# The inverse root of the feed-forward's variance, by one power on GpSimd instead of logarithm, exponential and a Newton step

**Profiler page.** How to read it: one execution, slowest core, us unless ns; L and a number is a source line. 1 busy time by engine, 2 the same in 40 slices (tenths; PEclk the granted TensorE clock), 3 DMA queues, 4 the chain that set the end, 5 groups by cost and what they waited for, 6 DMA issues and landing times.

```text
span 420.9 us, 11663 instructions; the slowest of 8 cores (414.8 to 420.9 us)
## 1 busy us (share of the span) xinstructions
PE 392.7 (93%) x4185; PEld 276.6 (66%) x4185; DVE 324.2 (77%) x782; ACT 303.6 (72%) x690; POOL 288.5 (69%) x279
## 2 busy tenths in 40 slices
PE   7983889999999999999999999999999999997985
PEld 3641345766767677776777777776777767676863
DVE  3794669869778796968878796967879796997543
ACT  3538455668788696968879696878869696866765
POOL 8685697967595957758595957759595866895000
PEclk9696889999999999999999999999999999998999
DMA  5894051351835517373436445092551505143200
GB/s 100 212 291 135 0 100 32 71 102 19 223 64 106 118 30 129 127 148 81 72 58 195 84 119 102 14 237 41 114 120 35 103 2 101 23 81 66 37 2 19
DMA packets 94062, 39.08 MB, mean 93 GB/s; under 512 B 82104, under 2 KB 92086, under 8 KB 93238
## 3 DMA queue, kind: packets, MB, share of 16 engines
q1 hardware_dynamic: 93574, 37.82, 41.4%
q10 hardware_dynamic: 432, 0.52, 1.0%
HBM read 18.21 MB, written 0.20 MB: 44 GB/s over the span
## 4 chain that ended last, share of the span: by engine, by line
PE 78%; DVE 7%; ACT 3%; issue 2%; DVEq 0%; ACTq 0%
PE bank L908 22%; PE bank L918 17%; PE pm_a L997 8%; PE bank L976 8%; PE bank L961 8%; PE pm_a L1026 5%; PE pm_b L1043 4%; PE bank L944 2%; PE pm_b L1026 2%; DVE rot_sin L1513 1%; PE pm_a L1003 1%; PE pm_b L1014 1%; DVE rot L1501 1%; PE pm_b L1009 1%; ACT squares L1241 1%
## 5 line engine op out<-in xcount | busy, mean ns | idle before, releaser
L1807 POOL TENSOR_TENSOR rot<-rot,rot_sin 128x512 f32<-128x512 f32 x76 | 95.9, 1275 | 63.8 <-DVE rot_sin L1513 63.8
L908 PE MATMUL bank<-wqkv,xs 128*128 128x512 f32 x228 | 119.4, 614 | 4.6 <-DVE rot_sin L1513 3.4
L1825 POOL TENSOR_TENSOR rot<-rot,root 128x512 f32<-128x512 f32 x76 | 76.9, 1042 | 14.9 <-DVE root L1547 14.9
L1818 POOL TENSOR_TENSOR squares<-squares 128x512 f32<-128x512 f32 x76 | 76.2, 1003 | 8.0 <-ACT squares L1241 5.0
L1501 DVE TENSOR_TENSOR rot<-bank,table 128x512 f32<-128x512 f32 x76 | 50.7, 686 | 38.9 <-ACT squares L1241 38.7
L1513 DVE TENSOR_TENSOR rot_sin<-bank,table 128x256 f32<-128x256 f32 x152 | 56.6, 415 | 0.5
L918 PEld LDWEIGHTS bank<-square,probs 128*128 128x128 f32 x304 | 34.1, 141 | 30.6 <-issue 22.1
L1241 ACT ACTIVATE squares<-bank 128x512 f32<-128x512 f32 x76 | 43.0, 590 | 9.2 <-PE bank L908 8.9
L918 PE MATMUL bank<-square,probs 128*128 128x128 f32 x304 | 47.4, 279 | 1.9 <-ACT probs L1260 0.6
L908 PEld LDWEIGHTS bank<-wqkv,xs 128*128 128x128 f32 x228 | 36.5, 196 | 15.5 <-issue 7.2
L918 PE MATMUL bank<-square,rot 128*128 128x128 f32 x304 | 44.5, 279 | 0.0
(11 more groups left out here) (148 smaller groups left out, 694.4 us busy)
## 6 DMA issues: line engine op xcount, KB each, us to landing
vwin<-vtok SPq DMA_DIRECT2D x114, 128.0 KB, 3.0
wqkv<-in_wqkv SPq DMA_DIRECT2D x6, 1536.0 KB, 8.3
vwin<-vtok SPq DMA_DIRECT2D x76, 64.0 KB, 2.2
wo<-in_wo SPq DMA_DIRECT2D x6, 512.0 KB, 4.4
w<-in_w SPq DMA_DIRECT2D x6, 341.0 KB, 3.6
scales<-in_scales SPq DMA_DIRECT2D x1, 768.0 KB
w<-in_w SPq DMA_DIRECT2D x12, 64.0 KB
x<-in_x SPq DMA_DIRECT2D x4, 128.0 KB, 5.6
```

Of the source, the lines that this page charges most:

```text
L908: pe.matmul(dst, xs1[:, n % 2, :], wqkv[:, layer % 2, k * INNER + c * 512:k * INNER + (c + 1) * 512], start=True, stop=True).then_inc(S[f" ...
L1807: pool.tensor_tensor(r, r, rot_sin[:, k, heads_of(half), :, :].rearrange("p h a d -> p (h a d)"), ALU.add)\
L1818: pool.tensor_tensor(kept_part, kept_part, added_part, ALU.add).then_inc(S[f"{use}_folded"], 1)
L1825: pool.tensor_tensor(r, r, bcast(root[:, n % 2, heads], 2, DH), ALU.mult)\
```

**Starting point.**

| what | value |
|---|---|
| time, median of 3 runs | 420.95 us (419.27 to 422.75) |
| the profiled execution, its own time | 422.69 us |
| its span on core 6, the slowest (the others 414.8 to 418.1) | 420.9 us |
| TensorE (PE) busy | 392.7 us, 93% |
| VectorE (DVE) busy | 324.2 us, 77% |
| ScalarE (ACT) busy | 303.6 us, 72% |
| GpSimd (POOL) busy | 288.5 us, 69% |
| chain of work that ended last | PE 78%, DVE 7%, ACT 3%, issue 2% |
| mean granted clock of TensorE, core 6 | 0.971 (the others 0.982 to 0.987) |

**Task.**

```python
# six layers, x is (2, 1024, 128), float32
for i in range(DEPTH):
    x = attn_layer(shift_tokens(x), Wqkv[i], q_scale[i], k_scale[i], Wo[i]) + x
    x = ffn_layer(shift_tokens(x), ln_g[i], ln_b[i], W1[i], b1[i], W2[i], b2[i]) + x

def l2norm(t):                       # q and k, per head of 64
    return t / jnp.maximum(jnp.linalg.norm(t, axis=-1, keepdims=True), 1e-12)

def attn_layer(x, Wqkv, qs, ksc, Wo):
    q, k, v = ...                    # x @ Wqkv, 16 heads of 64
    q = l2norm(q) * qs
    k = l2norm(k) * ksc
    ...                              # rotary tables on q and k
    out = local_attention(q, k, v)   # windows of 32, each with the one before
    return out.transpose(0, 2, 1, 3).reshape(b, n, INNER) @ Wo

def ffn_layer(x, g, bln, W1, b1, W2, b2):
    mu = x.mean(-1, keepdims=True)
    var = ((x - mu) ** 2).mean(-1, keepdims=True)
    xn = (x - mu) / jnp.sqrt(var + 1e-05) * g + bln
    hg = xn @ W1 + b1
    a, gate = jnp.split(hg, 2, -1)
    return a * jax.nn.gelu(gate, approximate=False) @ W2 + b2
```

**Change tried.** The two ScalarE functions and the Newton step of VectorE go. GpSimd raises the variance (epsilon already added) to the power of a column that holds -0.5, and TensorE waits for that instead. The new instruction stands at one place in GpSimd's order in the loop, and at two places behind it. The table loads of ScalarE and the roots of q and k stay as they were.

```diff
--- before.py
+++ after.py
@@ -715,7 +715,7 @@
         ss, ss_clamped, ss_log = sb("ss", [P, QK_ROOTS]), sb("ss_clamped", [P, QK_ROOTS]), sb("ss_log", [P, QK_ROOTS])
         root = sb("root", [P, 2, QK_ROOTS])
         root_step = sb("root_step", [P, QK_ROOTS])
-        variance, var_log, ff_root, ff_step = (sb(x, [P, 1]) for x in ("variance", "var_log", "ff_root", "ff_step"))
+        variance, ff_root, minus_half = (sb(x, [P, 1]) for x in ("variance", "ff_root", "minus_half"))
         rot = sb("rot", [P, 2, 2, HEADS, 2, DH // 2])
         rot_sin = sb("rot_sin", [P, 2, HEADS, 2, DH // 2])
         qT = sb("qT", [P, 2, FT, P])
@@ -746,10 +746,10 @@
             "q_proj k_proj v_proj qT_done kT_done scores_done pT_done attended aT_done wo_done "
             "center_done var_done rstd_spread up_done down_done "
             "staged1 qT_copied kT_copied kT_copied_dve halo_carried q_squared k_squared v_copied exped pT_copied attnT_copied "
-            "staged2 xc_squared xn2_ready gelued ss_logged rooted var_logged ff_rooted "
-            "tabled q_turned0 q_turned1 k_turned0 k_turned1 q_summed k_summed clamped polished var_kept ff_polished "
+            "staged2 xc_squared xn2_ready gelued ss_logged rooted ff_rooted "
+            "tabled q_turned0 q_turned1 k_turned0 k_turned1 q_summed k_summed clamped polished var_kept "
             "maxed max_taken summed inverted weighted residual1 hatted gated x_ready "
-            "last_squared last_rooted last_inverted last_scaled last_turned last_kept "
+            "half_set last_squared last_rooted last_inverted last_scaled last_turned last_kept "
             "q_folded k_folded q_added q_scaled k_added k_scaled"
         ).split()
         y = sb("y", [P, GRID, P])
@@ -1010,7 +1010,7 @@
 
             def spread_rstd(n):
 
-                pe.wait_ge(S["ff_polished"], 3 * (n - HALO + 1))
+                pe.wait_ge(S["ff_rooted"], n - HALO + 1)
                 pe.matmul(p_spread, ff_root[:, :].broadcast_to([P, P]), ident,
                           start=True, stop=True).then_inc(S["rstd_spread"], 1)
 
@@ -1325,17 +1325,6 @@
                     act.wait_ge(S["k_scaled"], 2 * (n - 1))
                 act.activation(root[:, n % 2, :], ss_log[:, :], ACT.Exp, scale=-0.5).then_inc(S["rooted"], 1)
 
-            def ff_log(n):
-                act.wait_ge(S["var_kept"], n - HALO + 1)
-                act.activation(var_log[:, :], variance[:, :], ACT.Ln).then_inc(S["var_logged"], 1)
-
-            def ff_find_root(n):
-
-                act.wait_ge(S["var_logged"], n - HALO + 1)
-                if feeds(n - 1):
-                    act.wait_ge(S["rstd_spread"], n - HALO)
-                act.activation(ff_root[:, :], var_log[:, :], ACT.Exp, scale=-0.5).then_inc(S["ff_rooted"], 1)
-
             def ff_gelu(n, t):
                 f, layer = n - HALO, layer_of(n)
                 act.wait_ge(S["up_done"], 3 * f + t + 1)
@@ -1404,8 +1393,6 @@
                 copy_k(m - 1, 0)
                 ff_square(m - 2)
                 copy_q(m - 1, 0)
-                ff_log(m - 2)
-                ff_find_root(m - 2)
                 square(m, 0, "q", 0)
                 load_gelu()
                 ff_affine(m - 2)
@@ -1443,9 +1430,7 @@
             copy_v(BLOCKS - 1, 0)
             exp(BLOCKS - 2, 1)
             copy_probs(BLOCKS - 2, 0)
-            ff_log(BLOCKS - 3)
             copy_probs(BLOCKS - 2, 1)
-            ff_find_root(BLOCKS - 3)
             copy_v(BLOCKS - 1, 1)
             load_gelu()
             ff_affine(BLOCKS - 3)
@@ -1463,8 +1448,6 @@
             stage2(BLOCKS - 2)
             ff_square(BLOCKS - 2)
             copy_probs(BLOCKS - 1, 0)
-            ff_log(BLOCKS - 2)
-            ff_find_root(BLOCKS - 2)
             exp(BLOCKS - 1, 1)
             load_gelu()
             ff_affine(BLOCKS - 2)
@@ -1477,8 +1460,6 @@
             load_exp(BLOCKS - 2)
             stage2(BLOCKS - 1)
             ff_square(BLOCKS - 1)
-            ff_log(BLOCKS - 1)
-            ff_find_root(BLOCKS - 1)
             load_gelu()
             ff_affine(BLOCKS - 1)
             ff_gelu(BLOCKS - 1, 0)
@@ -1557,13 +1538,8 @@
                 f = n - HALO
                 dve.wait_ge(S["var_done"], f + 1)
                 if feeds(n - 1):
-                    dve.wait_ge(S["ff_polished"], 3 * f)
+                    dve.wait_ge(S["ff_rooted"], f)
                 dve.tensor_scalar(variance[:, :], p_var, 1e-5, None, ALU.add).then_inc(S["var_kept"], 1)
-
-            def ff_polish(n):
-                f = n - HALO
-                dve.wait_ge(S["ff_rooted"], f + 1)
-                newton(ff_root[:, :], variance[:, :], ff_step[:, :], "ff_polished", 3 * f)
 
             def largest(n, half):
                 dve.wait_ge(S["scores_done"], 2 * n + half + 1)
@@ -1702,7 +1678,6 @@
                 copy_k2(m - 1, 0)
                 turn_sin(m, 1, "k", 0)
                 ff_variance(m - 2)
-                ff_polish(m - 2)
                 copy_k2(m - 1, 1)
                 ff_norm(m - 2)
                 turn_cos(m, 0, "q", 0)
@@ -1746,7 +1721,6 @@
             polish(BLOCKS - 1)
             ff_variance(BLOCKS - 3)
             sums(BLOCKS - 2)
-            ff_polish(BLOCKS - 3)
             invert(BLOCKS - 2)
             weigh(BLOCKS - 2, 0)
             ff_norm(BLOCKS - 3)
@@ -1763,7 +1737,6 @@
             largest(BLOCKS - 1, 1)
             take_max(BLOCKS - 1, 1)
             ff_variance(BLOCKS - 2)
-            ff_polish(BLOCKS - 2)
             ff_norm(BLOCKS - 2)
             sums(BLOCKS - 1)
             invert(BLOCKS - 1)
@@ -1775,7 +1748,6 @@
             residual2(BLOCKS - 2)
             residual1(BLOCKS - 1)
             ff_variance(BLOCKS - 1)
-            ff_polish(BLOCKS - 1)
             ff_norm(BLOCKS - 1)
             ff_gate(BLOCKS - 1, 0)
             ff_gate(BLOCKS - 1, 1)
@@ -1817,6 +1789,14 @@
                         pool.wait_ge(S[f"{use}_folded"], 2 * n + 1)
                     pool.tensor_tensor(kept_part, kept_part, added_part, ALU.add).then_inc(S[f"{use}_folded"], 1)
 
+            def ff_find_root(n):
+                f = n - HALO
+                pool.wait_ge(S["var_kept"], f + 1)
+                if feeds(n - 1):
+                    pool.wait_ge(S["rstd_spread"], f)
+                pool.tensor_tensor(ff_root[:, :], variance[:, :], minus_half[:, :], ALU.pow)\
+                    .then_inc(S["ff_rooted"], 1)
+
             def scale(n, k, use, half):
                 pool.wait_ge(S[f"{use}_added"], 2 * n + half + 1)
                 pool.wait_ge(S["polished"], 3 * (n + 1))
@@ -1825,7 +1805,9 @@
                 pool.tensor_tensor(r, r, bcast(root[:, n % 2, heads], 2, DH), ALU.mult)\
                     .then_inc(S[f"{use}_scaled"], 1)
 
+            pool.memset(minus_half[:, :], -0.5).then_inc(S["half_set"], 1)
             pool.wait_ge(S["tables_loaded"], 16 * weights.TABLES)
+            pool.wait_ge(S["half_set"], 1)
             tables(0)
             tables(1)
             fold(0, 0, "q")
@@ -1862,6 +1844,7 @@
                 scale(m - 1, 1, "k", 0)
                 scale(m - 1, 1, "k", 1)
                 fold(m, 1, "k")
+                ff_find_root(m - 2)
                 add(m, 0, "q", 0)
             fold(BLOCKS - 2, 0, "q")
             add(BLOCKS - 2, 1, "k", 0)
@@ -1878,10 +1861,13 @@
             add(BLOCKS - 1, 1, "k", 0)
             add(BLOCKS - 1, 0, "q", 1)
             add(BLOCKS - 1, 1, "k", 1)
+            ff_find_root(BLOCKS - 3)
             scale(BLOCKS - 1, 0, "q", 0)
             scale(BLOCKS - 1, 1, "k", 0)
             scale(BLOCKS - 1, 0, "q", 1)
             scale(BLOCKS - 1, 1, "k", 1)
+            ff_find_root(BLOCKS - 2)
+            ff_find_root(BLOCKS - 1)
 
 
 # ---- launch: the host lays the inputs out, in the types they come in ----
```

**Estimate beforehand.** It took TensorE, 93% busy, to set the loop's pace, and the root to be on the path behind the loop. The sum was 420.95 - 1.9 - 0.4 and a little for the clock: 418.3 us, between 414.5 and 429.

**Outcome.** The kernel now needs 1.1% less time.

The changed kernel takes 415.71 us (median of 7 runs, 414.52 to 417.44), against 420.89 us for the kernel before (median of 7 runs, 419.27 to 422.75). The ratio is 0.9891, with a 95% interval from 0.9858 to 0.9923. So it is 5.2 us faster by the medians, 4.6 us by the ratio, and between 3.2 and 6.0 us by the interval. The profiled execution has spans of 410.6 to 413.5 us on the eight cores, where before they were 414.8 to 420.9 us.

The account below looks back on a forecast made before the run.

Parts of the forecast that it names:

- this wait: Behind the loop, block 16: TensorE waits 1.94 us for slow Newton instructions beside GpSimd's scaling; the power ahead saves about 1.9 us.
- the shorter chain from variance to spread: Last block: 1.05 us from variance to root lie bare before the spread; a power of 0.5 us returns some 0.4 us.
- The price of the power: GpSimd's power of one element a partition, priced by no row: estimated at 0.4 to 1.0 us.
- the strongest way to the other side: Power as a long software routine, 2 us each: 15 loop steps wait 0.8 us more, about 431 us; no own chance.
- off the path; I give the loop nothing for it: Loop: five freed instructions relieve ScalarE and VectorE of about 1 us a step, counted as no gain.
- a little: Behind the loop: some time at a lower clock may go with block 16's wait; no separate figure given.
- a gain of over 1%: Whole kernel: faster by over 1%, chance 0.16, against 0.58 for within 1% and 0.26 for slower by over 1%.

**Why the prediction came out right, and where its sum fell short.**

**The main cause.** The largest part of the gain (420.89 to 415.71 us) comes from one place behind the loop, the feed-forward of block 16, the first of the last three blocks, ahead of the matmul by which TensorE spreads the root (the spread). The prediction said that TensorE waits there for VectorE's slow Newton instructions, and that the power ends this wait. These are rows of the kernel before:

```profile
380.96 4.04 POOL L1825 TENSOR_TENSOR rot<-rot,root 128x512 f32<-128x512 f32 x4 [0.65 <-DVE root L1547]
...
383.05 0.96 DVE L1544 SCALAR_TENSOR_TENSOR ff_step<-ff_step,variance 128x1 f32<-128x1 f32 x1
...
384.05 0.96 DVE L1547 SCALAR_TENSOR_TENSOR ff_root<-ff_step,ff_root 128x1 f32<-128x1 f32 x1
...
385.07 0.49 PE L1014 MATMUL pm_b<-square,ff_root 128*128 128x128 f32 x2 [1.94 <-DVE ff_root L1547]
```

VectorE's three Newton instructions took 1.02, 0.96 and 0.96 us there instead of 0.16 us each, because GpSimd's four scalings of 128x512 ran beside them, and TensorE waited 1.94 us for the root. With the power used at this block alone the kernel took 416.86 us against 420.5 for the kernel before beside it, and the time from the spread of block 15 to that of block 16 fell from 28.50 to 26.49 us on all cores. With the power everywhere else and the Newton step at this block it stayed at 28.44 us, and the kernel took 417.77 us.

**It is the overlap that holds VectorE up.** With no power at all, but with the scalings made to wait for the root, the Newton instructions took 0.16 us each, and the time from the spread of block 15 to that of block 16 was 26.48 us. With the power moved behind the scalings this time was 28.93 us. The prediction named this wait, its length and its end, and it named GpSimd's scaling beside it. It forecast 1.9 us; the trace gave 2.06 us up to this spread, and 0.18 us from it to the next.

The Trainium skill, in "SBUF — State Buffer", section "Who interferes with whom", says that a VectorE instruction with two SBUF inputs contends with a GpSimd instruction that reads SBUF, and that the port pair which the two share is an exclusive lock. The traces agree: the held instructions have two inputs in SBUF, and each ended within 0.05 us of the end of a scaling, while the reduction of the row sums, with one input, took 1.22 us beside the first scaling and 1.22 us where no scaling ran beside it.

**The last block.** The prediction gave the shorter chain from variance to spread 0.4 us in the last block. The variance started at 409.92 and the spread at 411.18 before, 1.26 us apart; in the changed kernel these are 402.87 and 403.71, 0.84 us apart: 0.42 us. But these 0.42 us only came through to the end because ScalarE was relieved as well. With the power in place and ScalarE made to take Ln and Exp all the same, the spread came 0.42 us earlier, yet the normalised values then waited for ScalarE's table, and the time from the spread of block 17 to the end fell by only 0.16 us (21.65 to 21.49). With ScalarE relieved it is 20.90 us.

**The price of the power.** It was estimated at 0.4 to 1.0 us, since no row priced it, and is 0.55 us in all 18 instances. In the step of the loop read above the root is ready at 240.78 us, 0.57 us before TensorE loads it. So the strongest way to the other side, a power of some 2 us that makes each step wait, did not come about.

**The step that missed: "off the path; I give the loop nothing for it".** The prediction counted the Ln and Exp of ScalarE as work beside the path, worth nothing. They stood ahead of the Gelu table load of 1.28 us, and that load ended after the normalised values were ready, so that ScalarE's affine (the layer norm's scale and shift) started late. These are rows of the kernel before, in the loop:

```profile
243.72 1.28 ACT L1310 ACT_TABLE_LOAD   x1
...
244.58 0.29 DVE L1616 TENSOR_TENSOR xhat<-xc,pm_b 128x128 f32<-128x128 f32 x1
...
245.02 0.49 ACT L1306 ACTIVATE xn<-xhat,cols 128x128 f32<-128x128 f32 x1
```

The values are ready at 244.87 and the affine starts at 245.02, when the table is in. TensorE's first up-projection waits for the affine. In the chain of work that ended last it has this piece before the change, and then the one after it:

```profile
245.56 0.71 PE pm_a L1026 x4
```

```profile
205.59 0.64 PE pm_a L1026 x4
```

That is 0.07 of the 0.08 us that a step gained. Over 14 steps it is 0.8 us, with the 0.28 us of one slower step already taken off. With ScalarE made to take Ln and Exp again, for nothing, and the root still from the power, a step was back at 18.77 us, the time from the spread of block 17 to that of block 18 was 11.50 us instead of 11.15, and the end came 9.98 us behind that last spread instead of 9.74. From the first spread to the end that kernel took 323.1 us, the changed one 321.7, the one before 325.5. So of the 3.8 us some 1.5 came from ScalarE, and these were left out of the sum. An engine that is 72% busy can still end last at one place in each step.

The Trainium skill, in "ScalarE: Activation LUTs", section "What ACT_TABLE_LOAD costs", gives about 1283 ns for the load, and the traces have the same, 1.28 us. The page adds a drain of about 1380 ns to each switch; in the rows above the load ends at 245.00 and the next function starts at 245.02, and the measurement decides.

**What stays open: the clock.** The traces account for 2.06 + 0.18 + 0.77 + 0.8 = 3.8 us on a core whose clock did not fall. The medians moved by 5.2 us, and the ratio of the runs says 4.6 us, with an interval from 3.2 to 6.0. In the profiled execution before, three of the eight cores ran at the lower of TensorE's two clock levels (1.2 instead of 2.4 GHz) for some time soon after the wait, which cost each of them 1.65 us (14.20 instead of 12.55 us from the spread of block 16 to that of block 17). These rows are two stretches of core 3 (busy times of the engines, then the granted clock, the DMA share and GB/s):

```profile
382.00:385.00 3.00, 3.00 (x16) 3.00 (x17) 0.89 (x3) 2.18 (x5) 0.00 (x0) 0.57 0.77 137
385.00:390.00 5.00, 4.75 (x61) 4.21 (x60) 2.99 (x7) 3.01 (x6) 0.00 (x0) 0.92 0.43 76
```

A mean of 0.57 over 3 us and of 0.92 over 5 us makes 3.4 us at half clock. In the changed kernel no core does this. But with the Newton step put back at block 16 alone, and with the power behind the scalings, waits of 1.94 and 2.43 us were followed by no such fall on any of the eight cores profiled. So the wait alone does not bring it about each time.

The spans that were noted for all cores of every run narrow the rest down. The mean core took 416.4 us before (25 runs) and 412.1 us in the changed kernel (7 runs), 4.3 us less, so 0.5 us is left for the clock and for the time ahead of the first spread together. But the kernel with the Newton step put back at block 16, in which the wait stands as before, has no less left: its mean core took 413.8 us (10 runs), 2.6 us less, of which its trace accounts for 1.7. So what is left is not shown to come from the wait, and its cause stays open. The prediction gave the clock "a little". The measured time, 415.71 us, lies 2.6 us below its 418.3, near the low end of its range (414.5). It had put the chance of a gain of over 1% at 0.16, the lowest of its three. The ratio of 0.9891 is such a gain, with an interval that begins at 0.8%. The 1.5 us of ScalarE are the largest known part of the 2.6 us.

**Also open.** One step of the loop takes 18.97 us in the changed kernel, on every core, and 18.77 in the one where ScalarE keeps its functions. It costs 0.28 us of the gain. In that step ScalarE's copy of v starts 0.40 us after the matmul that it follows has ended, and 0.12 us in the other steps of the loop; what it waits for is not shown.

**What to carry to other kernels.**

Look at small instructions whose duration differs between their places: three instructions of one element a partition that take 1 us at one place and 0.16 us at all others are waiting for something inside their busy time, and no idle row says so. Where GpSimd works from SBUF in long instructions, put VectorE's short two-input chains ahead of that stretch, or give them to GpSimd ahead of its own work; the order was worth 2.5 us here, 28.93 against 26.44. And before work is called off the path, follow what stands behind it on its engine: two functions of 0.20 us delayed a table load, and with it the matmul.

**What was not expected of the hardware.**

GpSimd took 0.55 us for a power of one element a partition. A multiplication of 256 took 0.73 us and one of 512 took 1.04 us, which leaves about 0.4 us that does not grow with the size (an estimate from these two, whose tiles differ), so the power cost little more than that. GpSimd lost nothing in the overlap: its four scalings took 4.04 us with VectorE held up beside them, and 4.04 us where VectorE had no Newton step. In these traces all of the loss fell on VectorE's short instructions.
